# A two-hop graph Laplacian on one Trainium2 core: the first stage load in two column parts, the first block's high part made by VectorE from PSUM

## What was changed

Theta is fetched from ScalarE's queue instead of ahead of the tiles on SyncE's. The first staged tile is loaded as columns 0 to 805 and columns 806 to 1353, and ScalarE rounds and sums each part by itself; VectorE adds the two sums. The scale is now the reciprocal of (sum times (1 + exp(-theta))). For block 0 of tile 0, VectorE writes `L_hi`, then `head_LT`, straight from the transposed piece in PSUM, scaled and with the diagonal added; it does the same for `L_hi` of block 1 of tile 1. ScalarE makes `L_hi` of the other head blocks from PSUM too, instead of from `head_LT`. The transposes of the second staged tile stand behind TensorE's first three products, 2 fillers are issued in place of 4 and 3, and the order of the passes of blocks 0 and 1 is another.

```diff
-            sp.dma_start(th[:, :], theta.partition_broadcast(P)).then_inc(theta_in, 16)
-            load_head(0)
-            load_head(1)
+            load_head(0, 0, SPLIT, first_cols_in)
+            load_head(0, SPLIT, N, stage_in[0])
+            load_head(1, 0, N, stage_in[1])
...
         @block.scalar
+            act.dma_start(th[:, :], theta.partition_broadcast(P)).then_inc(theta_in, 16)
+            def first_row_sum():
+                act.wait_ge(first_cols_in, 16)
+                nc.scalar.activation(A_hi[:, 0, 0:SPLIT], row_stage[:, 0, 0:SPLIT], ACT.Copy,
+                                     accum_out=deg_begun[:, :]).then_inc(sum_begun, 1)
+                act.wait_ge(stage_in[0], stage_count(0))
+                nc.scalar.activation(A_hi[:, 0, SPLIT:N], row_stage[:, 0, SPLIT:N], ACT.Copy,
+                                     accum_out=deg[:, 0:1]).then_inc(deg_ready, 1)
...
-            def head_scale(k, m0, m1):
+            def head_block(k, m0, high_to):
-                nc.scalar.activation(head_LT[0:kr, k % 4, m0:m1, :], T[0:kr, m0:m1, (k % 4) * P:(k % 4 + 1) * P],
+                turned = T[0:kr, :, (k % 4) * P:(k % 4 + 1) * P]
+                if k == 1:
+                    act.wait_ge(own_scaled, 1)
+                nc.scalar.activation(L_hi[0:kr, m0:high_to, k * P:(k + 1) * P], turned[:, m0:high_to, :],
+                                     ACT.Copy, scale=s[0:kr, k:k + 1]).then_inc(hd_Lhi, 1)
+                if k == 1:
+                    act.wait_ge(own_high, 2)
+                nc.scalar.activation(head_LT[0:kr, k % 4, m0:HEAD, :], turned[:, m0:HEAD, :],
                                      ACT.Copy, scale=s[0:kr, k:k + 1]).then_inc(hd_scaled, 1)
...
-            row_sum(0)
-            act.wait_ge(T_made, 1)
+            first_row_sum()
+            row_sum(1)
+            act.wait_ge(T_made, 2)
             act.wait_ge(s_ready, 1)
-            head_scale(0, 0, 1)
-            act.wait_ge(T_made, 2)
-            head_scale(0, 1, 2)
-            act.wait_ge(hd_diag, 1)
-            head_high(0, 0, 1, 1)
-            head_high(0, 1, 2, 2)
-            row_sum(1)
+            head_block(0, 1, 2)
             act.wait_ge(s_ready, 2)
-            head_scale(1, 0, 2)
-            act.wait_ge(hd_diag, 2)
-            head_high(1, 0, 2, 3)
+            head_block(1, 0, 1)
             row_sum(2)
...
+            def own_block_high(k):
+                dve.wait_ge(T_made, k + 1)
+                dve.wait_ge(s_ready, k + 1)
+                v.scalar_tensor_tensor(L_hi[:, k, k * P:(k + 1) * P], T[:, k, k * P:(k + 1) * P], s[:, k:k + 1],
+                                       t0_ident[:, :], ALU.mult, ALU.add).then_inc(own_high, 1)
+            def first_block():
+                own_block_high(0)
+                v.scalar_tensor_tensor(head_LT[:, 0, 0, :], T[:, 0, 0:P], s[:, 0:1], t0_ident[:, :],
+                                       ALU.mult, ALU.add).then_inc(own_scaled, 1)
+                v.tensor_tensor(L_lo[:, 0, 0:P], head_LT[:, 0, 0, :], L_hi[:, 0, 0:P].bitcast(f32),
+                                ALU.subtract).then_inc(hd_Llo, 1)
...
             scale_of(0)
-            head_diagonal(0, 1)
+            first_block()
+            v.tensor_scalar(deg[:, 0:1], deg[:, 0:1], deg_begun[:, :], None, ALU.add).then_inc(deg_whole, 1)
             low(0)
-            head_low(0, 0, 1, 1)
-            head_low(0, 1, 2, 2)
+            head_low(0, 1, 2)
             scale_of(1)
-            head_diagonal(1, 3)
-            head_low(1, 0, 2, 3)
+            own_block_high(1)
+            head_diagonal(1)
+            head_low(1, 0, 2)
             low(1)
...
+            pe.wait_ge(first_cols_in, 16)
+            pe.wait_ge(stage_in[0], stage_count(0))
+            transpose_piece(0, BLK[0], 0).then_inc(T_made, 1)
+            keep_busy(2)
             def first_block():
                 pe.wait_ge(deg_ready, 1)
+                pe.wait_ge(own_high, 1)
+                one_pass(0, L_hi, A_hi, start=True)
+                pe.wait_ge(stage_in[1], stage_count(1))
+                transpose_piece(1, BLK[0], 1).then_inc(T_made, 1)
+                pe.wait_ge(hd_Llo, 1)
+                one_pass(0, L_lo, A_hi)
                 pe.wait_ge(hd_Lhi, 1)
+                one_pass(1, L_hi, A_hi, start=True)
                 pe.wait_ge(lo_ready, 1)
+                one_pass(0, L_hi, A_lo)
+                pe.wait_ge(hd_Llo, 2)
+                one_pass(1, L_lo, A_hi)
+                one_pass(1, L_hi, A_lo)
```

More of the change, by code:

```diff
@@ L66, in poly_graph_kernel @@
     HEAD = 2
+    SPLIT = 806
     def rows(k):
@@ L107, in poly_graph_kernel @@
         t = sb("t", [P, 2])
+        t_inv = sb("t_inv", [P, 2])
+        deg_begun = sb("deg_begun", [P, 1])
         deg = sb("deg", [P, NB])
-        rdeg = sb("rdeg", [P, NB])
+        s_inv = sb("s_inv", [P, NB])
         s = sb("s", [P, NB])
@@ L166, in poly_graph_kernel @@
         cleared, stage_cleared = sem("cleared"), sem("stage_cleared")
+        first_cols_in, sum_begun, deg_whole = sem("first_cols_in"), sem("sum_begun"), sem("deg_whole")
         th_exp, t_part, t_ready, t0i_ready = sem("th_exp"), sem("t_part"), sem("t_ready"), sem("t0i_ready")
@@ L173, in poly_graph_kernel @@
         xb_ready = sem("xb_ready")
-        deg_ready, rdeg_ready, s_ready = sem("deg_ready"), sem("rdeg_ready"), sem("s_ready")
+        deg_ready, s_inv_ready, s_ready = sem("deg_ready"), sem("s_inv_ready"), sem("s_ready")
         lo_ready, sign_mended, main_scaled = sem("lo_ready"), sem("sign_mended"), sem("main_scaled")
-        T_made, T_used = sem("T_made"), sem("T_used")
+        T_made = sem("T_made")
+        own_high, own_scaled = sem("own_high"), sem("own_scaled")
         hd_scaled, hd_diag, hd_Lhi, hd_Llo = sem("hd_scaled"), sem("hd_diag"), sem("hd_Lhi"), sem("hd_Llo")
@@ L269, in _, with load_head @@
         def _(sp):
-            def load_head(m):
-                sp.dma_start(row_stage[:, m, 0:N], full_tiles(adj)[:, m, :]).then_inc(stage_in[m], 16)
+            def load_head(m, c0, c1, signal):
+                sp.dma_start(row_stage[:, m, c0:c1], full_tiles(adj)[:, m, c0:c1]).then_inc(signal, 16)
             def load_stage(m, signal):
@@ L482, in row_sum @@
                                      accum_out=deg[0:lanes(k), k:k + 1]).then_inc(deg_ready, 1)
-            def head_scale(k, m0, m1):
+            def head_block(k, m0, high_to):
                 kr = lanes(k)
-                nc.scalar.activation(head_LT[0:kr, k % 4, m0:m1, :], T[0:kr, m0:m1, (k % 4) * P:(k % 4 + 1) * P],
-                                     ACT.Copy, scale=s[0:kr, k:k + 1]).then_inc(hd_scaled, 1)
[L490 to L494, removed]
+                turned = T[0:kr, :, (k % 4) * P:(k % 4 + 1) * P]
[6 more added lines that the diff above has]
+                nc.scalar.activation(head_LT[0:kr, k % 4, m0:HEAD, :], turned[:, m0:HEAD, :],
+                                     ACT.Copy, scale=s[0:kr, k:k + 1]).then_inc(hd_scaled, 1)
             def scale_main(main, blocks=range(MIX)):
@@ L526, in _ @@
                     act.wait_ge(hd_Llo, k - 2)
[L527 to L531, removed]
+                head_block(k, 0, 2)
                 if k == 7:
                     act.wait_ge(sign_mended, 1)
+                    act.wait_ge(deg_whole, 1)
                     nc.scalar.activation(D[:, :], deg[:, 0:NT], ACT.Sqrt).then_inc(rs_sqrt, 1)
@@ L649, in _ @@
             dve.wait_ge(th_exp, 1)
-            v.tensor_scalar_add(t[:, :], t[:, :], 1.0).then_inc(t_part, 1)
+            v.tensor_scalar_add(t_inv[:, :], t[:, :], 1.0).then_inc(t_part, 1)
             dve.wait_ge(t_part, 1)
-            v.reciprocal(t[:, :], t[:, :]).then_inc(t_ready, 1)
+            v.reciprocal(t[:, :], t_inv[:, :]).then_inc(t_ready, 1)
             dve.wait_ge(t_ready, 1)
@@ L681, in scale_of @@
                     dve.wait_ge(sign_mended, 1)
[L682 to L687, removed]
-                v.tensor_tensor(head_LT[:, k, k, :], head_LT[:, k, k, :], t0_ident[:, :], ALU.add).then_inc(hd_diag, 1)
@@ L690, in head_low @@
-            def head_low(k, m0, m1, count):
-                dve.wait_ge(hd_Lhi, count)
+                if k == 0:
+                    dve.wait_ge(sum_begun, 1)
+                    v.tensor_scalar(s_inv[:, 0:1], deg[:, 0:1], deg_begun[:, :], t_inv[:, 1:2],
+                                    ALU.add, ALU.mult).then_inc(s_inv_ready, 1)
+                else:
+                    v.tensor_scalar(s_inv[:, k:k + 1], deg[:, k:k + 1], t_inv[:, 1:2], None,
+                                    ALU.mult).then_inc(s_inv_ready, 1)
@@ new lines, in scale_of @@
+                dve.wait_ge(s_inv_ready, k + 1)
+                v.reciprocal(s[:, k:k + 1], s_inv[:, k:k + 1]).then_inc(s_ready, 1)
+            def own_block_high(k):
+                dve.wait_ge(T_made, k + 1)
+                dve.wait_ge(s_ready, k + 1)
+                if k == 1:
+                    dve.wait_ge(hd_scaled, 1)
```

(62 more changed lines are left out.)

## The computation

```python
t = sigmoid(theta)                       # two numbers
L = A / sqrt(rowsum) / sqrt(rowsum)^T    # laplacian(A)
S = I + t[0] * L + t[1] * L @ L
S = laplacian(S)
S = S * (top 4 of each row)              # the rest is 0
out = x + (S @ relu(layernorm(x))) @ W.T + b
```

## The kernel as it stood

| | |
|---|---|
| time before, median of 3 runs | 242.97 us (242.89 to 243.93) |
| time of the profiled execution | 243.16 us |
| its span | 241.0 us |
| PE busy | 235.2 us, 98% |
| DVE busy | 188.7 us, 78% |
| ACT busy | 91.7 us, 38% |
| share of PE in the chain that ended last | 94% |
| DMA, share of the 40 slices of the span | 5989805553992842899467103103000000000110 (tenths) |
| PE busy in the same slices | 6999999999999999999999999999999999999994 (tenths) |
| granted TensorE clock | full in every slice |

### One profiled run, no edit

The page is one execution under the profiler, slowest core; times in us unless marked ns, Lnnn a source line. Parts: engine busy times, 40 slices in busy tenths (PEclk is TensorE's granted clock), DMA queues, the critical chain, the costliest instruction groups (busy, mean ns, idle before and its releaser), DMA issues.

```text
span 241.0 us, 3382 instructions
## 1 busy us (share of the span) xinstructions
PE 235.2 (98%) x1188; PEld 199.0 (83%) x1188; DVE 188.7 (78%) x306; ACT 91.7 (38%) x193; POOL 64.6 (27%) x71
## 2 busy tenths in 40 slices
PE   6999999999999999999999999999999999999994
PEld 6888888878898889889889888888988988966793
DVE  1598979999833979979879989979969897958373
ACT  3696894395417026044426225226222412020001
POOL 3000005600022700000000770563266076272400
PEclk9999999999999999999999999999999999999999
DMA  5989805553992842899467103103000000000110
GB/s 184 420 301 316 189 14 133 160 115 99 360 314 71 236 123 89 277 272 303 80 186 171 30 22 73 18 16 74 0 22 22 1 16 16 11 14 8 25 54 3
DMA packets 24546, 29.17 MB, mean 121 GB/s; under 512 B 15543, under 2 KB 19950, under 8 KB 24534
## 3 DMA queue, kind: packets, MB, share of 16 engines
q1 hardware_dynamic: 23142, 27.36, 38.5%
q0 software_dynamic: 1392, 1.66, 2.7%
HBM read 28.29 MB, written 0.71 MB: 120 GB/s over the span
## 4 chain that ended last, share of the span: by engine, by line
PE 94%; DMA 2%; DVE 2%; ACT 1%; issue 0%; SPq 0%
PE U L1000 28%; PE U L1001 27%; PE U L1002 27%; PE U L996 3%; PE U L995 3%; DMA row_stage<-in_adj_dram 2%; PE T L974 1%; PE U L1008 1%; DVE prod L955 1%; PE U L1074 1%; PE U L1120 1%; ACT prod L561 1%; PE U L982 1%; PE U L983 1%; PE U L987 1%; DVE V L958 0%
## 5 line engine op out<-in xcount | busy, mean ns | idle before, releaser
L1000 PE MATMUL U<-A_hi,L_lo 128*128 128x512 f32 (+3 forms) x321 | 118.4, 369 | 0.2 <-ACT prod L561 0.2
L1001 PE MATMUL U<-A_lo,L_hi 128*128 128x512 f32 (+3 forms) x321 | 118.1, 368 | 0.0
L1002 PE MATMUL U<-A_hi,L_hi 128*128 128x512 f32 (+3 forms) x321 | 118.1, 368 | 0.0
L1000 PEld LDWEIGHTS U<-A_hi,L_lo 128*128 128x128 f32 (+1 forms) x321 | 59.2, 185 | 11.2 <-ACT prod L561 0.4
L1001 PEld LDWEIGHTS U<-A_lo,L_hi 128*128 128x128 f32 (+1 forms) x321 | 59.1, 184 | 10.4
L1002 PEld LDWEIGHTS U<-A_hi,L_hi 128*128 128x128 f32 (+1 forms) x321 | 59.0, 184 | 10.4
L456 POOL DMA_INDIRECT scrap<-g_scratch,scrap x20 | 23.1, 1157 | 82.9 <-DVE scrap L900 78.3
L499 ACT ACTIVATE LT<-LT,s 128x128 f32<-128x128 f32 x80 | 24.3, 390 | 35.6 <-DVE LT L717 35.6
L456 POOL DMA_INDIRECT h<-g_scratch,scrap x20 | 23.4, 1172 | 13.3 <-DVE scrap L900 8.4
L561 ACT ACTIVATE prod<-U 128x1354 f32<-128x1354 f32 (+1 forms) x10 | 13.0, 1297 | 33.7 <-PE U L996 21.6
L821 DVE CUSTOM_DVE_ANT_0 prod<-prod,vec_bc 128x1354 f32<-128x1354 f32 (+1 forms) x15 | 23.4, 1559 | 2.0 <-DMA prod<-in_adj_dram 0.9
(11 more groups left out here) (147 smaller groups left out, 190.3 us busy)
## 6 DMA issues: line engine op xcount, KB each, us to landing
prod<-in_adj_dram SPq DMA_DIRECT2D x19, 677.0 KB, 4.9
row_stage<-in_adj_dram SPq DMA_DIRECT2D x32, 160.0 KB, 4.8
vec_bc<-vec_scratch SPq DMA_DIRECT2D x3, 677.0 KB, 4.0
row_stage<-in_adj_dram SPq DMA_DIRECT2D x2, 677.0 KB, 5.2
V<-in_adj_dram SPq DMA_DIRECT2D x2, 677.0 KB
prod<-in_adj_dram SPq DMA_DIRECT2D x2, 338.5 KB
row_stage<-in_adj_dram SPq DMA_DIRECT2D x32, 16.0 KB
V<-in_adj_dram SPq DMA_DIRECT2D x1, 338.5 KB
```

Source lines behind the costliest of these rows:

```text
L1000: mm.matmul(o, lo, A_hi[:, k, c0:c1], start=(k == 0), stop=False)
L1001: mm.matmul(o, hi, A_lo[:, k, c0:c1], start=False, stop=False)
L1002: return mm.matmul(o, hi, A_hi[:, k, c0:c1], start=False, stop=False)
```

## Expected

TensorE was taken to bound the kernel. Its first product would start 2.0 us earlier, most of that given back at block 2 waiting on VectorE; the remaining 0.75 us would reach the end: 242.2 us, range 241.5 to 242.9.

## Measured

New time over old: 1.0043, so close to no change.

The changed kernel took 244.36 us (median of 15 runs, 244.06 to 245.02) against 243.49 us for the kernel before in the same comparison (15 runs, 242.82 to 244.16): a ratio of 1.0043, 95% interval 1.003 to 1.0055. It is slower by about 0.9 us, where 0.75 us less was forecast. The profiled execution after took 245.02 us (span 242.9 us, before 241.0). It is one of the two longest of the 15, 0.66 us above their median, so its rows show somewhat more of the loss than a typical execution has.

A forecast was written before the change was run, and what follows sets the result against it.

The forecast's parts named there:

- the landing time: First tile's load, issued 0.46 us sooner (0.82 instead of 1.28), was taken to land near 5.4 us.
- The way to slower that the prediction named: Block 0: fewer fillers, lower clock, six passes at 1.2 us instead of 0.6, 244.9 us; slower by over 0.5%: chance 0.03.
- VectorE's chain: Start of block 2: VectorE's L_lo ends near 16.2 us, TensorE waits some 0.6 us, 0.75 us ahead of before.
- nothing is given back behind block 2: After block 2 VectorE needs 2.2 us a block and PE 3.7, so the 0.75 us lead reaches the end.

## Review

### Why the prediction was wrong

- The main cause: **theta's load on ScalarE's queue made the first tile land late.** The forecast said that the tile, issued 0.46 us sooner, would land near 5.4 us and that the first product would start near 7.5. The tile landed near 7.1 us, against 5.85 us before, and the first product started at 9.08, against 9.50 before. With theta alone moved to ScalarE's queue in the kernel before, the tile landed at 7.0 us and the kernel took 245.1 us against 242.97 (ratio 1.0068, interval 1.0045 to 1.0091). With theta alone put back in the changed kernel the ratio was 0.9998 (0.9967 to 1.003), where the whole change had 1.0043 (1.003 to 1.0055). The step that failed is the landing time: it counted only the issue time that the move saves and gave nothing for what theta's transfer does to the tile beside it. Even the 0.46 us of issue held for the first of the tile's two parts only, as the second was issued near 1.28 us, like the whole tile before. The load in two parts is not the cause: with the tile loaded whole and theta still on ScalarE's queue it landed at 6.9 us, and the kernel took 1.0115 times as long as before (1.0084 to 1.0147).
- Theta's load is 1 KB, yet it holds up others wherever it stands. Behind the first tile, it left the DMA at 0 to 82 GB/s for over a microsecond, and the second tile landed at 9.3 us instead of 7.6. At the head of the queue the slow stretch (55 to 162 GB/s) is over by 3.6 us, when theta has landed. The Trainium skill, in "DMA: Bandwidth & Descriptors", section "Issuing engines are not separate DMA queues", says that transfers started by any engine end up on the same 16 DMA engines and interleave, so that another issuing engine saves only the time to initiate. On the saving, the trace agrees: 0.46 us of issue were saved. The measurement goes further than that rule, since the move did not only save little but made the tile land some 1.2 us later. Whether a second queue adds to the harm of the small transfer itself was not separated.
- **The way to slower that the prediction named, a lower clock in the first passes, came true in part.** The forecast gave 0.03 to a kernel slower by over 0.5%, and 244.9 us for this way. In the profiled execution, after a 1.7 us pause and with 2 fillers in place of 7, three passes and the transposes between them ran at half speed; a pass took 1.27 us instead of 0.62. This cost about 1.75 us between the first product and block 2: 9.97 us (9.08 to 19.05) against 8.22 with theta put back in the changed kernel (7.89 to 16.53, less a wait of 0.42). The kernel before with 1 and 0 fillers in place of 4 and 3 and nothing else took 1.0042 times as long (1.0008 to 1.0076), and 6 more fillers in the changed kernel (12 and 4 in place of 8 and 2) brought it to 1.0008 (0.999 to 1.0026). So the fillers were doing work. The two causes feed each other, as the late tile makes the pause; their costs do not add, and either repair takes most of the loss away. The late tile costs time without slow passes as well: with theta alone moved, the first pass was at the upper level, and block 2 still started 1.72 us late.
- The Trainium skill, in "TensorE: Matmul & The Clock Gate", section "What's actually happening", says that the low level is the default and that recent activity releases it. The traces agree in direction. In the changed kernel TensorE paused for 1.71 us, worked for 1.96 us on transposes and fillers, and then ran its passes 1.27 us apart. With theta alone moved in the kernel before, it paused for 1.59 us, worked for 4.2 us with the old fillers, and its first two passes were 0.70 us apart.
- The forecast also said that VectorE's chain, and not TensorE, would set the start of block 2. This held where the tile was in time. With theta put back in the changed kernel the first product started at 7.89 us (forecast 7.5), L_lo of block 2 was done at 16.38 (forecast 16.2), TensorE waited 0.42 us for it and block 2 started 0.60 us ahead (forecast 0.75). In the changed kernel itself TensorE was the later one, 0.5 us behind VectorE.
- **That nothing is given back behind block 2, so that the lead there reaches the end, did not hold either.** With theta put back the lead of 0.60 us was 0.07 us after block 6 in the profiled execution, its span was that of the kernel before (241.0 us), and the median did not move (ratio 0.9998, 0.9967 to 1.003). In other executions some of the lead may reach the end: three of nine took 242.58 to 242.73 us, where the lowest on record before is 242.82. Block 6 waits for ScalarE, ScalarE for the row sum of tile 10, and tile 10 came at 29.93 us, in the kernel before at 29.59, though its load had been issued 0.58 us sooner (23.00 against 23.58). Before, block 6 had 0.62 us to spare (its L_lo was done at 32.37 and TensorE came at 32.99), which no list of waits shows. So even without theta's move and the slow passes, a gain at the start had about 0.6 us of room and met a wait. The same wait is in the trace of the changed kernel with more fillers (0.67 us). What sets tile 10's landing was not tested. Nor were the other parts of the change (L_hi made from PSUM, the new order of passes) run by themselves.

### What to carry to other kernels

Before moving a small load off the queue that feeds the first tiles, look at when the tiles land, not at when they are issued: a 677 KB tile landed at 4.6 us with a 1 KB broadcast behind it in the queue, at 5.85 with it ahead, and at 7.0 with it on another queue. Fillers that keep TensorE busy ahead of the first products are part of the critical path; when the start is rearranged, read the pass-to-pass times again. A lead won at the start is worth only the slack of every later stage, so read for each block when its operand was ready and when TensorE came, also where no wait is listed.

### What the runs showed of the hardware that was not expected

- The first tile, 677 KB, took 3.8 us from issue to landing with theta behind it on the same queue (0.82 to 4.64), 4.6 us right behind theta, and 6.1 to 6.2 us with theta on the other queue (two kernels that load it whole). In two parts beside theta it took 5.5 us in one profiled execution and 6.3 in another.
- The granted clock was recorded as full (1.00) in the stretch from 10 to 15 us of the changed kernel, while its passes went from 1.27 to 0.62 us apart; in the kernel before with fewer fillers, passes 1.26 us apart were recorded as 0.50. The level had to be read off the durations.
- Tile 10's load, issued 0.58 us sooner in the changed kernel with theta put back than in the kernel before, landed 0.34 us later.
